# Two attention and expert layers: heads for two steps at once, statistics a batch ahead, a short setup, routing among the tiles

**Profiler page.** How to read it: one execution, slowest core, us unless ns; L and a number is a source line. 1 busy time by engine, 2 the same in 40 slices (tenths; PEclk the granted TensorE clock), 3 DMA queues, 4 the chain that set the end, 5 groups by cost and what they waited for, 6 DMA issues and landing times. The chain is left out here.

```text
span 1355.6 us, 28026 instructions
## 1 busy us (share of the span) xinstructions
PE 1137.5 (84%) x8357; PEld 887.9 (66%) x8396; DVE 795.9 (59%) x2140; ACT 563.0 (42%) x993; POOL 636.2 (47%) x1174
## 2 busy tenths in 40 slices
PE   2779899889779997999389999988994999899950
PEld 1557666667558886888256776766773788688840
DVE  2558778888664543544247777778673655345532
ACT  1336666566523342334124455544452333333320
POOL 3335544257407106840377786343762360188026
PEclk9989999999969997999589999999997899999985
DMA  4773433233103112211223332322330121122122
GB/s 127 258 227 107 136 115 109 80 112 117 39 26 95 52 39 62 70 51 37 70 82 94 103 108 85 91 80 88 104 97 16 51 87 43 45 71 68 43 68 77
DMA packets 142431, 116.20 MB, mean 86 GB/s; under 512 B 24704, under 2 KB 136064, under 8 KB 142208
## 3 DMA queue, kind: packets, MB, share of 16 engines
q1 hardware_dynamic: 134144, 98.22, 24.3%
q0 software_dynamic: 8192, 16.79, 4.1%
HBM read 63.54 MB, written 52.43 MB: 86 GB/s over the span
## 5 line engine op out<-in xcount | busy, mean ns | idle before, releaser
L931 DVE TENSOR_REDUCE row_max<-PS 128x2 f32<-128x512 f32 (+1 forms) x448 | 294.8, 686 | 45.1 <-PE PS L665 34.7
L916 ACT ACTIVATE scratch<-PS 128x1024 f32<-128x1024 f32 (+1 forms) x256 | 233.8, 915 | 85.8 <-PE PS L697 62.5
L1288 DVE TENSOR_TENSOR scratch<-PS,scratch 128x512 f32<-128x512 f32 x160 | 110.7, 692 | 194.8 <-PE PS L1236 194.8
L692 PE MATMUL PS<-q_shifted,k_heads 128*128 128x256 f32 x1024 | 206.4, 319 | 18.9 <-DVE q_shifted L1003 18.8
L1261 ACT ACTIVATE scratch<-PS 128x512 f32<-128x512 f32 x160 | 95.8, 599 | 281.7 <-PE PS L1225 281.7
L665 PE MATMUL PS<-k_heads,q_heads 128*128 128x512 f32 x448 | 197.1, 476 | 2.1 <-DMA k_heads<-k_rows 2.1
L1244 PEld LDWEIGHTS PS<-w_down,scratch 128*128 128x128 f32 x1280 | 169.0, 193 | 17.7 <-issue 3.9
L692 PEld LDWEIGHTS PS<-q_shifted,k_heads 128*128 128x128 f32 x1024 | 157.4, 195 | 30.3 <-DVE q_shifted L1003 25.0
L1244 PE MATMUL PS<-w_down,scratch 128*128 x1280 | 170.2, 276 | 3.0 <-ACT scratch L1261 3.0
L1122 POOL DMA_INDIRECT y_rows<-y_slots,slot x96 | 94.2, 981 | 166.3 <-POOLq L1176 140.4
L1103 POOL DMA_INDIRECT x_slots<-work,slot x128 | 125.1, 978 | 98.7 <-DVE gate L258 64.2
(11 more groups left out here) (154 smaller groups left out, 1891.2 us busy)
## 6 DMA issues: line engine op xcount, KB each, us to landing
q_heads<-q_rows SPq DMA_DIRECT2D x128, 128.0 KB, 2.0
k_heads<-k_rows SPq DMA_DIRECT2D x512, 32.0 KB, 1.9
scratch<-x_slots SPq DMA_DIRECT2D x160, 64.0 KB, 1.8
y_slots<-scratch SPq DMA_DIRECT2D x160, 64.0 KB, 1.6
q_rows<-qk_hi SPq DMA_DIRECT2D x64, 128.0 KB, 1.9
k_rows<-qk_hi SPq DMA_DIRECT2D x64, 128.0 KB, 2.0
x_slots<-y_rows SPq DMA_DIRECT2D x2, 2560.0 KB, 12.6
q_rows<-qk_lo SPq DMA_DIRECT2D x32, 128.0 KB, 1.9
```

Source lines behind the costliest of these rows:

```text
L692: mm = pe.matmul(out[:, at:at + S], self.k_heads[g][:, j, k * P:(k + 1) * P], self.q_shifted[g % 2][:, :], start=(k == 0), stop=(k == 1 an ...
L916: act.activation(probs[g % 2][:, 2 * part:2 * part + 2, left:2 * S], PS[:, KEYS_BANK + 2 * part:KEYS_BANK + 2 * part + 2, left:2 * S], ACT ...
L931: dve.tensor_reduce(self.row_max[g % 2][:, q, heads[0]:heads[-1] + 1, SHIFT_ROW:SHIFT_ROW + 1], out, AX.X, ALU.max).then_inc(max_ready, 1)
L1288: dve.tensor_tensor(hid[1 - u], PS[:, UP_BANK + 1 - u, :], sg[1 - u], ALU.mult)\
```

**Timings so far.**

| what | value |
|---|---|
| median of 3 runs | 1357.41 us |
| profiled execution, its time | 1357.4 us |
| profiled execution, its span | 1355.6 us |
| mean granted TensorE clock | 0.936 |
| busy TensorE / weight load | 1137.5 / 887.9 us |
| busy VectorE / ScalarE / GpSimd | 795.9 / 563.0 / 636.2 us |
| DMA q1: packets, MB | 134144, 98.22 |

**Task.**

```python
# x: 16 x 256 x 128 fp32; 16 heads of 8; 8 experts, top 2, hidden 512
x = x + attn_a(layernorm(x))    # full softmax attention, output projection and bias
x = x + ffn(layernorm(x))
x = x + attn_b(layernorm(x))    # biases, rotary q and k, causal mask
x = x + ffn(layernorm(x))
# ffn: logits = x @ wg.T + bg; weights = softmax over the best two logits
#      out = sum over e of weights[:, e] * ((silu(x @ Wgate[e].T) * (x @ Wup[e].T)) @ Wdown[e].T)
```

**Change tried.** It touches setup, the head loads, the norm's place in the pipeline, the aux bank's order in layer b, and the routing of the second half.

- Setup's block issues five transfers; the others go at t = FIRST, at t = -4 and after. FIRST is now -16. The key heads are zeroed by VectorE at t = -12.
- The rings of heads hold six steps. A load brings two steps, at even t, ahead of that step's stores. Parts are stored by two transfers a tensor, one of them with the source repeated.
- bn_stats and the rough root come a batch earlier, the normalised rows at g = 0, the second norm's rows at g = 2.
- In layer b values and their copy move to u = 3, followed by the second transposes and, after the last scores, the router logits.
- The routing stages of the second half run on VectorE behind tiles 0 to 7; its count on TensorE and its exponential on ScalarE come at tile 3.

```diff
-RING = GROUPS
+RING = 3 * PAIR
-STORES = 16 * (PARTS - 1)
+FIRST, LAST = -GROUPS * (LEAD + 2), STEPS + GROUPS * LAG
+STORES = 16 * 2
...
+    def early(self, sp):
+        d = self.dram
+        self.load_x(sp, 1)
+        sp.dma_start(self.rows["a_o"][:, :], self.every_row("rows_a_o", D)).then_inc(self.row_loaded, 16)
+        self.store_edges(sp, 0)
+        self.load_x(sp, 2)
+        sp.dma_start(self.staged_masks, d["masks"]).then_inc(self.masks_loaded, 16)
+        self.store_edges(sp, 1)
+        self.load_x(sp, 3)
+        self.store_edges(sp, 2)
+        self.load_x(sp, 4)
...
-        for part, src in enumerate((hi, hi, lo) if n == 0 else (hi, lo, hi)):
-            sp.dma_start(self.part_rows(rows, part), src).then_inc(stored, 16)
+        hi_at, lo_at = ((slice(0, 2), 2), (slice(0, 3, 2), 1))[n]
+        sp.dma_start(rows[:, hi_at, :], hi.unsqueeze(1).to_broadcast((P, 2, S))).then_inc(stored, 16)
+        sp.dma_start(rows[:, lo_at, :], lo).then_inc(stored, 16)
+    def load_heads(self, sp, m, loaded):
+        b, g = divmod(m * PAIR, GROUPS)
+        rows = slice(g * P, (g + PAIR) * P)
+        slots = slice(m * PAIR % RING, m * PAIR % RING + PAIR)
+        q = self.q_rows[b % SLOTS][rows, :].rearrange("(g p) n -> p g n", p=P)
+        sp.dma_start(self.q_heads[:, slots, :].bitcast(F32), q).then_inc(loaded, 16)
+        k = self.k_rows[b % SLOTS][rows, :].rearrange("(g p) n -> p g n", p=P)
         for j in range(QUAD):
             r = slice(ROW * j, ROW * j + ROW)
+            sp.dma_start(self.k_heads[r, slots, j, :].bitcast(F32), k[r, :, :]).then_inc(loaded, 16)
...
-                    if RING <= t < STEPS:
-                        heads(t)
+                    m = (t + PAIR) // PAIR
+                    if t % PAIR == 0 and RING // PAIR - 1 <= m < STEPS // PAIR:
+                        heads(m)
...
+                    if u == 3 and rotary and new is not None:
+                        values(new)
...
-                    if u == 2 and rotary and new is not None:
-                        values(new)
                     if u == 3 and old is not None:
+                        if rotary:
+                            second_transposes(new, old)
+                        else:
+                            routed(old)
+                def aux_third(u, old):
+                    if u == 3 and rotary and old is not None:
+                        routed(old)
...
-                    if rotary and u == 1 and next_batch(t) is not None:
-                        new_stats(next_batch(t))
+                    if rotary and u == 1 and later_batch(t) is not None:
+                        new_stats(later_batch(t))
...
+                    if t == FIRST + GROUPS and L == "a":
+                        for i in range(RING):
+                            dve.memset(self.k_heads[:, i, :, :].bitcast(F32), 0.0).then_inc(heads_zeroed, 1)
...
-                    if g == 3 and nxt is not None:
+                    if g == 0 and nxt is not None:
                         at_least(pool, xaT_done, nxt)
                         self.norm_rows(pool, "p", nxt, norm, self.xn)
+                    if g == 2 and old is not None:
+                        self.norm_rows(pool, "f", old, norm2, self.work[:, row_tiles(old), :])
...
-        BEFORE = 4
+        COUNT, TURNS = 3, (0, 1, 1, 2, 3, 4, 5, 5, 6, 7)
...
-                if routing is not None:
-                    routing.count(pe)
-                    pe.wait_ge(routing.done, 13)
-                    pe.wait_ge(routing.copied, 1)
...
+                        if routing is not None and isinstance(t, int) and t == COUNT:
+                            routing.count(pe)
+                            pe.wait_ge(routing.done, 13)
+                            pe.wait_ge(routing.copied, 1)
```

More of the change, by code:

```diff
@@ L271, in __init__ @@
                                   for part in ("hi", "lo"))
-        self.q_heads = [sb(f"q_heads{i}", [P, S], F32R) for i in range(RING)]
-        self.k_heads = [sb(f"k_heads{i}", [P, QUAD, S], F32R) for i in range(RING)]
+        self.q_heads = sb("q_heads", [P, RING, S], F32R)
+        self.k_heads = sb("k_heads", [P, RING, QUAD, S], F32R)
         self.w_gate = [sb(f"w_gate_{n}", [P, EXPERTS * HIDDEN], F32R) for n in ("hi", "lo")]
@@ L341, in setup @@
         nc, d = self.nc, self.dram
-        self.first_loaded, self.x1_loaded, self.masks_loaded, self.table_loaded, self.edges_stored = (
-            self.sem(n) for n in ("first_loaded", "x1_loaded", "masks_loaded", "table_loaded", "edges_stored"))
+        self.first_loaded, self.x1_loaded, self.masks_loaded, self.table_loaded, self.edges_stored, self.row_loaded = (
+            self.sem(n) for n in ("first_loaded", "x1_loaded", "masks_loaded", "table_loaded", "edges_stored",
+                                  "row_loaded"))
         constant_set = self.sem("constant_set")
@@ L348, in _ @@
             def _(sp):
[L349 to L358, removed]
+                self.load_x(sp, 0)
                 sp.dma_start(self.ident, d["consts"][:, C_IDENT:C_IDENT + P]).then_inc(self.first_loaded, 16)
@@ L361, in _ @@
                     sp.dma_start(self.w_att[n][:, :], d[f"w_{n}"]).then_inc(self.first_loaded, 16)
[L362 to L376, removed]
             @block.gpsimd
@@ L389, in _, with load_x, store_edges @@
                     pool.memset(self.v_ones[g][:, :, :, DH:DH + 1], 1.0)
+    def load_x(self, sp, b):
+        tiles = slice(PAIR * b, PAIR * (b + 1))
+        sp.dma_start(self.X[:, tiles, :], self.x_tiles(0)[:, tiles, :]).then_inc(self.x_loaded[b], 16)
+    def store_edges(self, sp, i):
+        for rows in (self.q_rows[i], self.k_rows[i]):
+            sp.dma_start(self.part_rows(rows, PARTS - 1), self.dram["shift_rows"]).then_inc(self.edges_stored, 16)
+    def early(self, sp):
[9 more added lines that the diff above has]
+        self.load_x(sp, 4)
     def part_rows(self, rows, part):
@@ L395, in store_parts @@
     def store_parts(self, sp, b, n, stored):
-        rows = (self.q_rows, self.k_rows)[n][b % SLOTS]
+        rows = (self.q_rows, self.k_rows)[n][b % SLOTS].rearrange("(p r) n -> p r n", r=PARTS)
         hi, lo = (part[b % 2][:, n, :].bitcast(F32) for part in (self.qk_hi, self.qk_lo))
-        for part, src in enumerate((hi, hi, lo) if n == 0 else (hi, lo, hi)):
-            sp.dma_start(self.part_rows(rows, part), src).then_inc(stored, 16)
[L402 to L406, removed]
+        hi_at, lo_at = ((slice(0, 2), 2), (slice(0, 3, 2), 1))[n]
[8 more added lines that the diff above has]
+        k = self.k_rows[b % SLOTS][rows, :].rearrange("(g p) n -> p g n", p=P)
         for j in range(QUAD):
             r = slice(ROW * j, ROW * j + ROW)
-            sp.dma_start(self.k_heads[t % RING][r, j, :].bitcast(F32), k[r, :]).then_inc(loaded, 16)
+            sp.dma_start(self.k_heads[r, slots, j, :].bitcast(F32), k[r, :, :]).then_inc(loaded, 16)
     def every_row(self, name, n):
@@ L423, in tables @@
             pool.tensor_copy(to[:, :], self.staged_masks[:, at:at + n]).then_inc(masks_done, 1)
-        pool.wait_ge(self.first_loaded, 16 * 5)
+        pool.wait_ge(self.first_loaded, 16 * 4)
         pool.tensor_copy(self.ident_b[:, :], self.ident).then_inc(masks_done, 1)
@@ L452, in load @@
         def load(sp, t):
+            if t == FIRST:
+                self.early(sp)
+            if t == -GROUPS:
+                self.store_edges(sp, 3)
+            if -GROUPS <= t < -1:
+                self.load_x(sp, t + GROUPS + 5)
             if t == 0:
@@ L503, in norm_stats @@
         mean_var = self.mean_var[w][b % 2]
+        at_least(dve, s["var_done"], PAIR * b)
         for j in range(PAIR):
@@ L571, in attention @@
         (xaT_done, xaT_ready, proj_done, hi_ready, rot_done, turned_ready, qk_used, v_done, v_used,
-         o_done, x_ready, x2T_done, x2T_ready, lg_done, lg_used, biased, w_scaled) = (
+         o_done, x_ready, x2T_done, x2T_ready, lg_done, lg_used, biased, w_scaled, heads_zeroed) = (
             self.sem(f"{tag}_{n}") for n in
             ("xaT_done", "xaT_ready", "proj_done", "hi_ready", "rot_done", "turned_ready", "qk_used", "v_done",
-             "v_used", "o_done", "x_ready", "x2T_done", "x2T_ready", "lg_done", "lg_used", "biased", "w_scaled"))
+             "v_used", "o_done", "x_ready", "x2T_done", "x2T_ready", "lg_done", "lg_used", "biased", "w_scaled", "heads_zeroed"))
         norm, norm2 = self.norm_sems(f"{tag}_p"), self.norm_sems(f"{tag}_f")
         stored = [[self.sem(f"{tag}_{n}_stored{i}") for i in range(2)] for n in "qk"]
-        loaded = [self.sem(f"{tag}_heads_loaded{i}") for i in range(RING)]
+        loaded = [self.sem(f"{tag}_heads_loaded{i}") for i in range(RING // PAIR)]
         probs = [self.scratch[:, 2048 * i:2048 * (i + 1)].rearrange("p (j n) -> p j n", j=QUAD)
@@ L604, in next_batch, with later_batch @@
             return new_batch(t + GROUPS)
+        def later_batch(t):
+            return new_batch(t + 2 * GROUPS)
         def old_batch(t):
```

(102 more changed lines are left out.)

1 line of the change is left out of this document (removed).

**Outcome.** Faster: a run takes 3.6% less time than it did.

The changed kernel takes 1307.62 us (median of 4 runs, 1307.08 to 1311.33), where the kernel before takes 1357.28 us beside it: 49.7 us less, a ratio of 0.9638, 95% interval 0.9618 to 0.9658.

The account below looks back on a forecast made before the run. TensorE was taken to bound the steady part of both attention layers, waiting at the joints for a serial chain of small steps. Terms summed to 46.7 us, less 5 kept back: 1357.4 - 41.7, about 1316 us, within 1301 to 1334.

Parts of the forecast that it names:

- Setup: 9.7 us: Start of the kernel: with five setup transfers the block ends near 3.7 us, first statistics no longer at 13.43; 9.7 us off.
- the six memsets fit while TensorE waits: Start of the kernel: zeroing the key heads, now behind the first statistics, fits into TensorE's waiting; no separate size given.
- Statistics ahead: 21 us: Waits for normalised rows, both layers: 53.5 us, 35.1 without the start; layer b's head wait stays, some moves; 21 us gained.
- this wait of 4.08 us typical: Lead-in of layer b: TensorE's wait for normalised rows, 4.08 us, taken as typical and met once per batch.
- 6.2 us to turn into a wait for the value copy: Between batches: some of the wait for normalised rows becomes a wait for the value copy, counted as 6.2 us.
- The 5 us kept back: Whole kernel: 5 us withheld from the 46.7 us sum, since a wait taken from TensorE is partly found again at the next.
- Values of layer b: 9 us: Layer b: values moved to u=3 remove most of 15.7 us spent on the rotation's parts; other engines limit it: 9 us.
- The rival: Layer b: sharing the auxiliary bank costs 2 us per batch (32 us), plus an equal VectorE stall: 1364 us; slower 0.03.
- Heads for two steps: 3 us: Head loads: two steps at once, asked for ahead of the next store, shorten the 6.9 us wait for k_heads by 3 us.
- Routing among the tiles: 4 us: Expert stages: frees about 4 us per layer, gives back some 2 by count and activation tables; net 4 us for two layers.

**Why the prediction was right, and where its terms were off.**

The forecast was 1316 us within 1301 to 1334; measured were 1307.6 us. The main cause of the gain is the norm's serial chain, taken off TensorE's path: with the statistics and the normalised rows of both norms put back alone the kernel took 1337.7 us, 30.0 us more, and TensorE waited 56.1 us for those rows again, against 16.4 us.

Undone alone, the parts cost 30.0 us (statistics), 11.7 (layer b's values), 8.7 (routing), 7.7 (setup) and 4.1 (heads). They add up to 62.3 us where the whole change brought 49.7. Each difference is uncertain by several microseconds: held as ratios against the kernel before beside them, the parts cost 31.9, 12.4, 12.6, 11.8 and 5.8 us. The lead, that is how much sooner than in the kernel before the same instruction starts, says the same of the sum: at the last step of layer b the five kernels were 63.2 us behind the changed one, all together, where the changed one was 52.3 us ahead of the kernel before. So the parts are not independent.

**Setup: 9.7 us.** Right at its own place: the first statistics moved from 13.43 to 3.57 us, the first transposes from 18.42 to 8.56 us. But the prediction said that the six memsets fit while TensorE waits, and that step failed. They hold up the second batch's statistics on VectorE, ScalarE takes the root of those ahead of its copy of the first batch, and TensorE waits for that copy:

```profile
9.88 0.91 DVE L1042 MEMSET k_heads<- 128x1024 f32 x1 [0.16 <-issue]
10.70 0.42 DVE L517 BATCH_NORM_STATS2 stats_p<-X 128x6 f32<-128x128 f32 x2
...
11.44 0.30 ACT L528 ACTIVATE log_var_p<-mean_var_p,eps 128x2 f32<-128x2 f32 x1 [5.88 <-DVE mean_var_p L521]
...
11.88 0.37 ACT L898 ACTIVATE xaT<-PS 128x256 f32<-128x256 f32 x1
...
12.39 1.19 PE L734 MATMUL PS<-xaT,w_a_q 128*128 128x256 f32 x2 [3.17 <-ACT xaT L898]
```

Where the memsets stood elsewhere, the longest such wait was 0.6 us (in the setup block, or a batch later), and with four memsets in the same place it was 1.0 us. With setup and memsets back in one block alone, 7.7 us were lost.

**Statistics ahead: 21 us.** Right in mechanism, too small: put back alone, they cost 30.0 us. In the lead-in of layer b a batch takes 8.94 us (628.93 to 637.87) where it took 12.53 (678.06 us and this start), as counted on:

```profile
665.53 0.66 PE L730 MATMUL PS<-consts,xn 128*128 128x128 f32 x2 [4.09 <-POOL xn L538]
```

The prediction called this wait of 4.08 us typical, once per batch. It was not: only the four batches of the two lead-ins had waits of 3.8 to 4.1 us; the body of layer a had six in 16 batches, of 0.9 to 2.1 us, the body of layer b one. Without the start these waits came to 35.1 us; 7.9 us stayed, as the prediction said, and 27.2 us went. It also counted 6.2 us to turn into a wait for the value copy; that wait is 1.9 us (four times 0.5).

The other term that was missing is the clock. In the kernel before TensorE waited 1.99 us for these rows at 162.6 us. Stretches of that kernel behind this wait (columns: the stretch, its length, busy us of TensorE, weight loads, VectorE, ScalarE and GpSimd, granted clock, DMA share, GB/s):

```profile
160.00:162.00 2.00, 2.00 (x24) 1.17 (x24) 1.31 (x3) 1.24 (x2) 1.60 (x6) 1.00 0.26 72
162.00:164.00 2.00, 0.59 (x4) 0.15 (x2) 1.62 (x3) 0.38 (x1) 1.72 (x5) 1.00 0.51 144
...
166.00:168.00 2.00, 2.00 (x10) 1.92 (x9) 0.99 (x3) 0.75 (x1) 1.65 (x4) 0.50 0.34 98
168.00:170.00 2.00, 2.00 (x21) 0.77 (x19) 1.50 (x4) 1.02 (x1) 0.06 (x1) 0.69 0.31 86
170.00:172.00 2.00, 2.00 (x15) 1.81 (x13) 1.82 (x6) 0.82 (x2) 0.37 (x2) 1.00 0.16 45
```

TensorE works again from 164.6 us, but from 166 to 169 us at 0.50 of its clock, that is at 1.2 GHz: 10 matmuls in 2 us, where the stretches at full clock behind it hold 15 to 25 (of mixed shapes). At this one place the changed kernel's lead grew by 3.7 us, at the next batch, with a wait of 2.09 us and half clock behind it, 3.8 us. The four shorter waits of that layer's body, 4.7 us together, had no half clock behind them and gave 5.5 us. From step 12 to the end of layer a the gain is 12.9 us for 8.8 us of waits. "TensorE: Matmul & The Clock Gate" of the Trainium skill, "What's actually happening", says that a gate passes the clock by how busy the array has been of late, and that activity releases it; the trace agrees, with 0.59 us busy of the 2 us from 162 us and the fall at 166 us. The length of a wait alone does not decide it. With the statistics put back alone TensorE waited 2.4 us up to 155.8 us, and the clock stayed at 1.00 (columns as above):

```profile
154.00:156.00 2.00, 0.22 (x2) 0.25 (x3) 0.61 (x2) 0.00 (x0) 1.86 (x3) 1.00 0.71 204
156.00:158.00 2.00, 2.00 (x18) 1.93 (x17) 0.82 (x3) 1.51 (x2) 1.92 (x5) 1.00 0.04 13
```

**The 5 us kept back.** The prediction took them off since a wait taken from TensorE is partly found again at the next one. That did happen: the waits for normalised rows, for the rotation's parts, for routing and for heads shrank by 73.7 us together, while TensorE's whole idle time fell by 44.8 us (from 218.1 to 173.3). But the terms of 21, 9, 3 and 4 us had been cut for it already, and a further 5 us was too much, as the sum had nothing for the clock: for the same 8357 matmuls TensorE was busy 5.9 us less, with a mean granted clock of 0.943 against 0.936. The largest place where a wait was found again lies in layer a. By step 9 the changed kernel was 27.7 us ahead, by step 12 only 16.4. GpSimd there waits 20.0 us for pieces of weights, with the 5 MB zero fill ahead of them; the second norm's rows come late, TensorE waits 7.5 us for them, and its clock falls while it idles (GpSimd's wait from 60 to 110 us, and stretches of the changed kernel, columns as above):

```profile
POOL w_gate_hi L501 <- DMA work<-in_w_gate: 20.0, 4, 11.1
```

```profile
74.00:78.00 4.00, 1.50 (x16) 0.59 (x8) 2.63 (x5) 1.67 (x4) 1.12 (x3) 0.99 0.88 234
78.00:82.00 4.00, 0.00 (x0) 0.00 (x0) 0.00 (x0) 0.00 (x0) 2.51 (x9) 0.50 0.87 281
82.00:90.00 8.00, 6.49 (x35) 4.72 (x36) 1.86 (x5) 2.43 (x3) 4.39 (x9) 0.50 0.17 51
90.00:92.00 2.00, 2.00 (x10) 1.70 (x10) 1.46 (x3) 0.39 (x2) 0.21 (x1) 0.61 0.69 200
```

7.5 us of wait cost 11.3 us of lead. In the kernel before GpSimd waited 16.4 us in the same window, but TensorE, held up by its wait for heads, came later and didn't meet it; with single-step loads put back, which brought a wait for heads again, it didn't meet it either. With the fill spread over ten transfers alone GpSimd waited 10.3 us and TensorE 4.4 us; the time, 1304.95 us, is not told from the changed kernel's by its interval. So the fill is part of the cause of the wait, and the rest stays open.

**Values of layer b: 9 us.** 13.8 of the 15.7 us of wait went, and with the old order put back alone 11.7 us were lost. Other engines limited it less than was assumed. The rival, that the auxiliary bank would cost 2 us per batch, did not come: from step 8 to 63 layer b gained 12.1 us, about 0.9 us per batch. The sum for that rival does not come out either: 32 us and an equal stall on top of 1316 us make 1380 us, not 1364.

**Heads for two steps: 3 us.** Undone alone it cost 4.1 us, within the spread. The prediction counted one wait of 6.9 us; there was a second, of 2.1 us at step 9, with half clock behind both. The first stood where SyncE had asked for the heads right behind the zero fill. With single-step loads put back TensorE waited 14.2 us for heads early in layer a and 0.3 us elsewhere. By the leads the two waits were worth 8.9 and 3.6 us at their places; it brings so little in the end since TensorE, once past them, meets the wait for the second norm's rows.

**Routing among the tiles: 4 us.** Mis-sized: put back alone it cost 8.7 us; by the leads of single executions it was worth 3.3 us in the first expert stage and 3.9 us in the last. The tiles start sooner as forecast: the first transpose comes 1.75 us after SyncE starts loading, against 6.57. TensorE's waits for routing, 13.8 us, went, and part of them came back as waits for the transfers of tiles, 19.6 us against 10.4; with routing put back alone they were 13.8 and 10.2 us again. The sum again left out the clock: it is back at full by about 354 us, 4 us after the first tile, where before it was back by about 395, 10 us after it. Of the lead of 36.2 us at tile 3, 4.6 us are gone by tile 6, behind the count and two table loads of 1.28 us each.

**What to carry to other kernels.**

Price a short wait of TensorE by what follows it: look at the granted clock in the stretch behind the wait before the wait's length alone goes into a sum; here waits of 2.0 and 2.1 us with half clock behind them were worth 3.7 and 3.8 us. Where a small serial chain on three engines stands between batches, its start can move a batch ahead; undone alone, that cost 30 us where the whole change brought 50, and no buffer had to be added for it. Ask also what else stands in the queue of the engine that the chain moves onto: six memsets ahead of one statistic made TensorE wait 3.2 us, where that wait was at most 0.6 us without them.

**What the runs showed of the hardware.**

- The clock can fall behind a short wait: after waits of 2.0 and 2.1 us it was at 0.50 for about 3.4 us, when TensorE had already begun again (at 164.6 us, half clock from 166 to 169 us). A wait of 2.4 us in another run was not followed by half clock. In a wait of 7.5 us the clock fell at about 78 us, and it stayed at half until about 91.6 us, 8 us after the matmuls had started again at 83.5 us, though TensorE was busy without a gap from 84 us.
- A busy DMA queue holds up others' transfers. In the kernel before, issuing the four 32 KB loads of k_heads right behind the fill kept SyncE 5.11 us, against 1.82 us in a calm stretch. In the changed kernel the weight pieces between 44 and 80 us landed in 5.4 us (median) while that queue held the DMA engines 97% busy, and in 2.7 us between 80 and 110 us, at 36%. "DMA: Bandwidth & Descriptors" of the Trainium skill, "Issuing engines are not separate DMA queues", says that all transfers run on the same 16 DMA engines and interleave, whichever engine starts them; the interleaving agrees with the later landing here, and as SyncE issued all of these transfers, no run bears on the rest.
